# Graph attention and a gated FFN on one core: W1 loaded a block sooner, part of the first FFN product among the last values, odd low parts on VectorE, the last output in other banks

## The chip, the cores and the metric

One core of a Trainium2 chip runs the whole program. The metric is the device time of one execution in microseconds, the median of several. Engines are named as the profile names them: PE (TensorE), DVE (VectorE), ACT (ScalarE), POOL (GpSimd), SP (the queue that issues nearly all DMAs).

## The reference, cut to what matters

```python
# x: 3327 x 256, padded to 3328 = 26 tiles of 128; adj: 3327 x 3327, sparse
n = layernorm(x)
scores = where(adj.T, (n @ Wq.T) @ (n @ Wk.T).T, -1e30)
x = x + where(adj.T, softmax(scores, axis=1), 0) @ (n @ Wv.T)
h = layernorm(x)
probs, idx = top_k(softmax(h @ router_w.T), 2)      # 64 experts, capacity 256
...                                                 # rank of each token in its expert's queue
y = gelu(h @ w1.T + b1, approximate=False) @ w2.T + b2   # the same w1 (1024 x 256), w2 for every expert
out = x + y * (sum of the gates of the picks that fit)
```

## The kernel before

All matrix products are made of float32 operands split into a high and a low part; each product is three matmuls (high by high, high by low, low by high). A high part is a copy by ACT, a low part is a subtraction on DVE or POOL.

**Attention.** Queries go in 13 blocks of 256. In a block the keys go in 13 units of 256. A unit's way is: `scores` on PE (12 matmuls), `mask` on DVE, which adds a mask that ACT made from the edges (`make_mask`) and writes to a slot of a ring of 17; `keep_max` on DVE. When a block's 13 units are through, PE turns the maxima (`turn_max`), DVE reduces them (`maximum`), PE spreads them (`spread_max`). Then for each unit: `shift` (DVE, three of 13 on POOL) subtracts the maximum, `exps` on ACT takes the exponential twice (once rounded into `pT_hi`, once in full into the slot), `probs_lo` on POOL writes the low part `pT_lo`, and `values` on PE (12 matmuls) adds to the block's sums in two banks. `pT_hi` and `pT_lo` have three buffers, so ACT's `exps` of a unit waits for the values of three units before.

The program is software-pipelined by a step number s, one unit a step: at step s PE does the scores of unit s and then the values of unit s-16, ACT and POOL the exponentials and low part of unit s-14. Each engine runs its own list in order and waits on semaphores. Blocks 0 to 12 hold units 0 to 168. Behind unit 168 there are no more scores: PE has the values of units 153 to 168 alone, and they wait for ACT, DVE and POOL.

Beside that, for each finished block: `residual` and `moments` (DVE), `second_norm` (POOL), `normalise` (ACT), `turn_xhat` (PE), `router_hi` (ACT), `router_lo` (DVE), `logits` (PE), `take_logits` (DVE), and every third block the gates. The normalised block goes to DRAM by `store_xhatT`.

**FFN.** W1 is loaded in four pieces (`load_w1`) into the space of the edges: three into the half that held block 11's, the last into block 12's. `w1_hi` (ACT) and `w1_lo` (POOL) split them into the space of the keys that are done with. They stand in the steps of the last block from its tenth unit on. W2 goes the same way through four slots of the ring. Then for each block b: `hidden(b)` (48 matmuls in four pairs p), `gelu` and `hidden_hi` (ACT), `hidden_lo` (DVE), `output(b)` (48 matmuls), `result(b)` (DVE: add b2, multiply by the gate, add the residual), and a store. `hidden(b+1)` stands before `output(b)`. The four pairs of `hidden` write the two score banks, `max_ps` and `shift_ps`; `output` writes the two banks of the attention sums, and `last_output` too, after `result` of the block before has read them.

Of the kernel before, what the change touches and what calls it, by code (L numbers as in the profile page):

```python
# [6 lines left out]
ALU = mybir.AluOpType  # L7
# [19 lines left out]
def build(nc, x, edges, Wq, Wk, WvT, router_wT, w1T_in, b1, w2T_in, b2, out):  # L27
# [21 lines left out]
    with ExitStack() as ctx:  # L49
# [106 lines left out]
        y_ps = attn_ps  # L156

# [53 lines left out]
        probs_split = sem("probs_split")  # L211
        values_done = sem("values_done")
# [51 lines left out]

        block = ctx.enter_context(nc.Block())

        @block.sync
        def _(sp):
# [37 lines left out]
            load_residual(0)  # L306
            for b in range(1, BLOCKS):
                if b + 1 < BLOCKS:
                    if b > 1:
                        sp.wait_ge(masks, UNITS * (b - 1))  # L310
                    else:
                        sp.wait_ge(first_masks, UNITS)
                    load_edges(b + 1)
                if b >= 2:
                    store_x1(b - 2)
                load_residual(b)
                if b >= 2:
                    store_xhatT(b - 2)

# [13 lines left out]

            def load_w2(p):
                sp.wait_ge(probs_split, FREE[p] - RING + 1)
                sp.dma_start(pair_slot[p], w2T_in[2 * p * P:(2 * p + 2) * P].rearrange("(f p) d -> p f d", p=P)) \
                    .then_inc(w2_in[p], 16)

            def load_final(b):
                sp.wait_ge(probs_split, ALL - UNITS + b + 1)  # L340
# [36 lines left out]
        def _(pool):  # L377
# [87 lines left out]
            for s in range(UNITS, ALL + SHIFT_AT):  # L465
                step(s)
            w1_lo(FP - 1)
            for p in range(FP):
# [3 lines left out]
                if p == 0:  # L472
                    second_norm(BLOCKS - 1)

        @block.tensor
        def _(pe):
# [69 lines left out]
            def values(h):  # L546
                c, u = divmod(h, UNITS)
                pe.wait_ge(probs_split, h + 1)
# [46 lines left out]

            pe.wait_ge(consts_made, 5)
# [19 lines left out]
            def step(s):  # L616
# [26 lines left out]

            def hidden(b):
                at = (b + 1) % 2
                pe.wait_ge(xhatT_in[at], 32 * (b // 2 + 1))
                for p in range(FP):
                    if b == 0:
                        pe.wait_ge(w1_split, p + 1)
                    at_least(pe, gelu_done, FP * (b - 1) + p + 1)  # L650
                    for i in range(2):
                        f = slice((2 * p + i) * P, (2 * p + i + 1) * P)
                        for k in range(KC):
                            mm = split_product(hidden_ps[p][:, i * B:(i + 1) * B], (w1T[0][:, k, f], w1T[1][:, k, f]),
                                               (qT_hi[:, at, k], qT_lo[:, at, k]), k == 0, k == KC - 1)
                    mm.then_inc(hidden_ready, 1)
# [17 lines left out]
            def last_output(b):  # L674
                pe.wait_ge(y_taken, 2 * b)
# [3 lines left out]
                for t, p in pairs:  # L679
                    pe.wait_ge(hidden_split, FP * b + p + 1)  # L680
                    for f in (2 * p, 2 * p + 1):
                        cols = slice(t * P, (t + 1) * P)
                        mm = split_product(y_ps[t][:, 0:D], (hT_hi[:, f, cols], hT_lo[:, f, cols]),
# [5 lines left out]
            hidden(0)  # L689
            for b in range(BLOCKS - 1):  # L690
                hidden(b + 1)
# [12 lines left out]
        def _(act):  # L704
# [92 lines left out]
            def step(s):  # L797
# [9 lines left out]
                if u == 9 and b >= 2:  # L807
                    router_hi(b - 2)
# [56 lines left out]
        def _(dve):  # L865
# [296 lines left out]
            def step(s):  # L1162
# [19 lines left out]
                if u == 9 and c >= 0:  # L1182
                    router_lo(c)
                if u == 12 and c >= 0:
# [5 lines left out]
            for s in range(UNITS, ALL + SHIFT_AT):  # L1190
                step(s)
            last = len(BATCHES) - 1
# [7 lines left out]
            def result(b):  # L1200
                dve.wait_ge(final_in[b], 16)
                for t in range(2):
                    m = 2 * b + t
                    if b < BLOCKS - 1:
                        dve.wait_ge(hidden_used, FP * (b + 1))
                    else:
                        dve.wait_ge(hidden_used, FP * b + (t + 1) * (FP // 2))
# [53 lines left out]
            result(BLOCKS - 1)  # L1261
# [35 lines left out]
```

## Time and profile before

| | |
|---|---|
| median of 3 runs | 735.26 us (732.03 to 735.71) |
| the profiled execution: time, span | 735.74 us, 734.0 us |
| PE busy | 708.3 us, 97% of the span |
| DVE, ACT, POOL busy | 68%, 56%, 43% |
| the longest waits of PE after the start | 4.4 us for POOL's low part; 2.7 us for DVE's `block_max` |

PE's busy time says where the bound is, and its waits say what is left to win. A line of the profile such as `L478` can be that of a helper: `split_product` makes all products but the values, so the tile names tell which product it is. In the FFN the tiles have the names of the space that they reuse: W1's parts are called `xnT_hi` and `xnT_lo`, the hidden activations `v_hi` and `v_lo`.

### The profile page before, as it was taken

The numbers are of one execution on the slowest core, as the hardware profiler recorded it, in microseconds if no ns is written. First come the engines' busy times: TensorE is split into PE (matmuls) and PEld (weight loads), VectorE is DVE, ScalarE is ACT, GpSimd is POOL, SyncE is SP. The second block draws the span as 40 slices with busy tenths as digits, with TensorE's granted clock in tenths as the row PEclk, the third lists the DMA queues.
The fourth block names the chain that finished last, engine by engine and source line by source line (L and its number), as shares of the span: only waits on it lengthen the run. The fifth ranks groups of instructions, "written<-read, shape, count | busy, mean of one in ns | idle before, by whom it ended". The sixth has DMA issues, their size and how long they took to land.

```text
span 734.0 us, 15337 instructions
## 1 busy us (share of the span) xinstructions
PE 708.3 (97%) x5962; PEld 702.6 (96%) x5962; DVE 495.9 (68%) x932; ACT 408.9 (56%) x774; POOL 315.3 (43%) x333
## 2 busy tenths in 40 slices
PE   4999999999999999999999999999978999999996
PEld 3999999999999999999999999999977999999996
DVE  4688666676767878777878777788847456365443
ACT  4653656565565646565655656465647665555442
POOL 5442556464555646464645546464657600000000
PEclk9999999999999999999999999999989999999999
DMA  9101010202020110102020201100055431212200
GB/s 293 55 2 63 1 48 30 77 29 77 16 90 17 55 50 24 69 29 77 30 77 15 91 15 52 55 26 32 18 157 161 132 127 44 87 62 70 87 29 29
DMA packets 28152, 45.81 MB, mean 62 GB/s; under 512 B 3504, under 2 KB 16432, under 8 KB 28080
## 3 DMA queue, kind: packets, MB, share of 16 engines
q1 hardware_dynamic: 27264, 44.25, 18.2%
q8 instruction: 47, 0.77, 0.4%
q10 hardware_dynamic: 816, 0.59, 0.3%
q14 instruction: 25, 0.20, 0.1%
HBM read 31.20 MB, written 13.63 MB: 61 GB/s over the span
## 4 chain that ended last, share of the span: by engine, by line
PE 87%; issue 4%; DVE 3%; POOL 3%; ACT 2%; DMA 1%; SPq 0%; DVEq 0%; POOLq 0%; ACTq 0%
PE score_ps L478 11%; PE score_ps L480 11%; PE score_ps L479 11%; PE attn_ps L556 10%; PE attn_ps L558 10%; PE attn_ps L557 10%; PE attn_ps L478 4%; PE attn_ps L479 4%; PE attn_ps L480 4%; POOL pT_lo L432 1%; PE max_ps L535 1%; DMA ring<-in_x 1%; PE q_ps L480 1%; PE q_ps L479 1%; PE q_ps L478 1%
## 5 line engine op out<-in xcount | busy, mean ns | idle before, releaser
L432 POOL TENSOR_TENSOR pT_lo<-ring,pT_hi 128x512 fp32r<-128x512 f32 x169 | 219.2, 1298 | 229.7 <-ACT ring L776 229.0
L775 ACT ACTIVATE pT_hi<-ring 128x512 fp32r<-128x512 f32 x169 | 106.2, 628 | 202.2 <-DVE ring L968 121.9
L478 PE MATMUL score_ps<-qT_hi,xnT_hi 128*128 128x256 f32 x780 | 217.9, 279 | 0.0
L479 PE MATMUL score_ps<-qT_lo,xnT_hi 128*128 128x256 f32 x780 | 216.8, 278 | 0.0
L480 PE MATMUL score_ps<-qT_hi,xnT_lo 128*128 128x256 f32 x780 | 216.7, 278 | 0.0
L556 PE MATMUL attn_ps<-v_hi,pT_hi 128*128 128x258 f32 x676 | 197.0, 291 | 7.4 <-POOL pT_lo L432 5.8
L557 PE MATMUL attn_ps<-v_lo,pT_hi 128*128 128x256 f32 x676 | 191.3, 283 | 0.0
L558 PE MATMUL attn_ps<-v_hi,pT_lo 128*128 128x258 f32 x676 | 191.2, 283 | 0.0
L903 DVE TENSOR_TENSOR ring<-score_ps,no_edge 128x512 f32<-128x512 f32 x169 | 116.5, 689 | 108.7 <-PE score_ps L480 92.8
L478 PEld LDWEIGHTS score_ps<-qT_hi,xnT_hi 128*128 128x128 f32 x780 | 147.0, 188 | 0.0
L479 PEld LDWEIGHTS score_ps<-qT_lo,xnT_hi 128*128 128x128 f32 x780 | 146.7, 188 | 0.0
L480 PEld LDWEIGHTS score_ps<-qT_hi,xnT_lo 128*128 128x128 f32 x780 | 146.7, 188 | 0.0
L556 PEld LDWEIGHTS attn_ps<-v_hi,pT_hi 128*128 128x128 f32 x676 | 128.3, 190 | 8.8 <-POOL pT_lo L432 8.2
L557 PEld LDWEIGHTS attn_ps<-v_lo,pT_hi 128*128 128x128 f32 x676 | 129.1, 191 | 0.0
L558 PEld LDWEIGHTS attn_ps<-v_hi,pT_lo 128*128 128x128 f32 x676 | 128.6, 190 | 0.0
L776 ACT ACTIVATE ring<-ring 128x512 f32<-128x512 f32 x169 | 104.0, 615 | 0.0
L739 ACT ACTIVATE no_edge<-edges_sb 128x512 bf16<-128x512 uint8 x156 | 95.9, 615 | 4.4 <-DVE ring L903 4.4
L968 DVE TENSOR_TENSOR ring<-ring,shift_ps 128x512 f32<-128x512 f32 x133 | 89.9, 677 | 1.8 <-PE shift_ps L543 1.8
L921 DVE TENSOR_TENSOR max_ps<-ring,max_ps 128x512 f32<-128x512 f32 x130 | 89.9, 691 | 1.6
L869 DVE TENSOR_TENSOR v_lo<-ring,v_hi 128x512 fp32r<-128x512 f32 x52 | 36.6, 707 | 70.2 <-ACT v_hi L711 70.2
L478 PE MATMUL attn_ps<-xnT_hi,v_hi 128*128 128x256 f32 x208 | 59.5, 286 | 2.7 <-DVE block_max L1208 2.7
L711 ACT ACTIVATE v_hi<-ring 128x512 fp32r<-128x512 f32 x52 | 32.8, 632 | 49.6 <-PE attn_ps L480 48.3
(145 smaller groups left out, 1066.6 us busy)
## 6 DMA issues: line engine op xcount, KB each, us to landing
edges_sb<-in_edges SPq DMA_DIRECT2D x13, 832.0 KB, 4.5
x<-in_x SPq DMA_DIRECT2D x13, 256.0 KB, 2.7
x_out<-x SPq DMA_DIRECT2D x13, 256.0 KB, 2.0
xhatT_out<-rT_hi SPq DMA_DIRECT2D x13, 256.0 KB, 2.1
xhatT_out<-rT_lo SPq DMA_DIRECT2D x13, 256.0 KB, 2.3
qT_hi<-xhatT_out SPq DMA_DIRECT2D x13, 256.0 KB, 2.8
qT_lo<-xhatT_out SPq DMA_DIRECT2D x13, 256.0 KB, 3.0
ring<-x_out SPq DMA_DIRECT2D x13, 256.0 KB, 3.0
```

Source lines behind the costliest of these rows:

```text
L432: g.tensor_tensor(pT_lo[:, h % 3], slot(h), pT_hi[:, h % 3], ALU.subtract).then_inc(probs_split, 1)
L478: pe.matmul(out_ps, lhs[0], rhs[0], start=start, stop=False)
L479: pe.matmul(out_ps, lhs[0], rhs[1], start=False, stop=False)
L480: return pe.matmul(out_ps, lhs[1], rhs[0], start=False, stop=stop)
L556: pe.matmul(attn_ps[t][:, 0:VW], hi, v_tiles[0][:, m], start=(m == 0), stop=False)
L557: pe.matmul(attn_ps[t][:, 0:D], hi, v_tiles[1][:, m, 0:D], start=False, stop=False)
L558: mm = pe.matmul(attn_ps[t][:, 0:VW], lo, v_tiles[0][:, m], start=False, stop=(m == TILES - 1))
L739: a.activation(no_edge[:, s % 2], edges_sb[:, at:at + W], ACT.Copy, bias=NO_EDGE, scale=-NO_EDGE) \
L775: a.activation(pT_hi[:, h % 3], slot(h), ACT.Exp).then_inc(exp_hi_out, 1)
L776: a.activation(slot(h), slot(h), ACT.Exp).then_inc(exp_out, 1)
L903: v.tensor_tensor(slot(s), score_ps[s % 2][:], no_edge[:, s % 2], ALU.add).then_inc(masked, 1)
L921: v.tensor_tensor(max_ps[:], slot(s), so_far, ALU.max).then_inc(max_seq, 1)
```

## The change

W1's first three pieces and the first normalised block are issued by SP in the loop of block 12, ahead of that block's residual. In the last block the low parts of the odd units are made by DVE, with a semaphore of their own; POOL's other low parts (W1's last piece, three of W2's) move in between. The first two pairs of `hidden(0)` stand before the values of the last block's first unit. `turn_xhat`, `router_hi`, `router_lo` and `logits` of block 11 stand later among the steps. The last output goes to the two score banks, and `last_result` adds gate times b2 to the residual ahead of it.

```diff
+        last_y_ps = hidden_ps[0:2]
...
+        def split_on_dve(h):
+            c, u = divmod(h, UNITS)
+            return c == BLOCKS - 1 and u % 2 == 1
...
 # sync
+                if b == BLOCKS - 1:
+                    load_xhatT(0)
+                    for p in range(FP - 1):
+                        load_w1(p)
                 load_residual(b)
                 if b >= 2:
                     store_xhatT(b - 2)
...
-            load_xhatT(0)
-            for p in range(FP):
-                load_w1(p)
+            load_w1(FP - 1)
...
 # gpsimd, step
-                if 0 <= s - SHIFT_AT < ALL:
-                    probs_lo(s - SHIFT_AT)
+                h = s - SHIFT_AT
+                if 0 <= h < ALL and not split_on_dve(h):
+                    probs_lo(h)
                 if b == BLOCKS - 1 and UNITS - FP < u:
                     w1_lo(u - (UNITS - FP) - 1)
+                if b == BLOCKS and u == 4:
+                    w1_lo(FP - 1)
+                if b == BLOCKS and u in (8, 10, 12):
+                    w2_lo(u // 2 - 4)
...
-            w1_lo(FP - 1)
-            for p in range(FP):
...
-                if p == 0:
-                    second_norm(BLOCKS - 1)
+            w2_lo(FP - 1)
+            second_norm(BLOCKS - 1)
...
 # tensor
+            def hidden(b, p):
+                at = (b + 1) % 2
+                pe.wait_ge(xhatT_in[at], 32 * (b // 2 + 1))
+                if b == 0:
+                    pe.wait_ge(masked, ALL)
+                    pe.wait_ge(w1_split, p + 1)
...
-                if u == 8 and b >= 2:
+                if u == (8 if b < BLOCKS else 10) and b >= 2:
                     turn_xhat(b - 2)
-                if u == 11 and b >= 2:
+                if u == 11 and 2 <= b < BLOCKS:
                     logits(b - 2)
+                if s == ALL + UNITS:
+                    logits(BLOCKS - 2)
+                if s == ALL + 3:
+                    hidden(0, 0)
+                    hidden(0, 1)
...
             def last_output(b):
-                pe.wait_ge(y_taken, 2 * b)
+                pe.wait_ge(gelu_done, FP * b + 2)
...
-            hidden(0)
+            hidden(0, 2)
+            hidden(0, 3)
...
 # vector
+            def probs_lo(h):
+                dve.wait_ge(exp_out, h + 1)
+                lo(pT_lo[:, h % 3], slot(h), pT_hi[:, h % 3]).then_inc(dve_split, 1)
...
+                if split_on_dve(h - 1):
+                    probs_lo(h - 1)
...
+            def last_result(b):
+                dve.wait_ge(final_in[b], 16)
+                for t in range(2):
+                    m = 2 * b + t
+                    v.scalar_tensor_tensor(out=final(b)[:, t], in0=b2_sb[:], scalar=gates[:, m:m + 1],
+                                           in1=final(b)[:, t], op0=ALU.mult, op1=ALU.add).then_inc(y_taken, 1)
+                for t in range(2):
+                    m = 2 * b + t
+                    dve.wait_ge(y_taken, m + 1)
+                    dve.wait_ge(hidden_used, FP * b + (t + 1) * (FP // 2))
+                    v.scalar_tensor_tensor(out=final(b)[:, t], in0=last_y_ps[t][:, 0:D], scalar=gates[:, m:m + 1],
+                                           in1=final(b)[:, t], op0=ALU.mult, op1=ALU.add).then_inc(out_ready, 1)
```

SP's list in block 12, before (`x_out` is a block's sums to DRAM, `x<-in_x` a residual, `xhatT_out` the store of a normalised block, `edges_sb<-in_w1T` W1, `ring<-in_w2T` W2):

```order
L299 DMA x_out<-x 128x512 [waits attn_taken]
L294 DMA x<-in_x 128x2x256 [waits xhat_ready,x1_stored]
L304 DMA xhatT_out<-rT_hi 128x512 [waits router_split]
L304 DMA xhatT_out<-rT_lo 128x512
L328 DMA qT_hi<-xhatT_out 128x512 [waits xhatT_stored,scores_ready]
L328 DMA qT_lo<-xhatT_out 128x512
L332 DMA edges_sb<-in_w1T 128x2x256 [waits masks] x4
L336 DMA ring<-in_w2T 128x2x256 [waits probs_split] x4
```

and now:

```order
L315 DMA x_out<-x 128x512 [waits attn_taken]
L330 DMA qT_hi<-xhatT_out 128x512 [waits xhatT_stored,scores_ready]
L330 DMA qT_lo<-xhatT_out 128x512
L334 DMA edges_sb<-in_w1T 128x2x256 [waits masks] x3
L310 DMA x<-in_x 128x2x256 [waits xhat_ready,x1_stored]
L320 DMA xhatT_out<-rT_hi 128x512 [waits router_split]
L320 DMA xhatT_out<-rT_lo 128x512
L334 DMA edges_sb<-in_w1T 128x2x256 [waits masks]
L356 DMA ring<-in_w2T 128x2x256 [waits probs_split] x4
```

Three pieces of W1 now stand ahead of the two waits for block 10's norm and router, one piece behind them.

POOL's list from W1's third low part on, before (`pT_lo` is a unit's low part, `rstd` and `shift` the second norm, `xnT_lo<-edges_sb` W1's low part, `xnT_lo<-ring` W2's):

```order
L463 TENSOR_TENSOR xnT_lo<-edges_sb,xnT_hi 128x2x256
L432 TENSOR_TENSOR pT_lo<-ring,pT_hi 128x512 x6
L437 TENSOR_TENSOR rstd<-var_eps,minus_half 128x2
L439 TENSOR_TENSOR shift<-minus_mean,rstd 128x2
L432 TENSOR_TENSOR pT_lo<-ring,pT_hi 128x512 x8
L463 TENSOR_TENSOR xnT_lo<-edges_sb,xnT_hi 128x2x256
L471 TENSOR_TENSOR xnT_lo<-ring,xnT_hi 128x512
```

and now:

```order
L486 TENSOR_TENSOR xnT_lo<-edges_sb,xnT_hi 128x2x256
L450 TENSOR_TENSOR pT_lo<-ring,pT_hi 128x512 x3
L486 TENSOR_TENSOR xnT_lo<-edges_sb,xnT_hi 128x2x256
L450 TENSOR_TENSOR pT_lo<-ring,pT_hi 128x512
L455 TENSOR_TENSOR rstd<-var_eps,minus_half 128x2
L457 TENSOR_TENSOR shift<-minus_mean,rstd 128x2
L450 TENSOR_TENSOR pT_lo<-ring,pT_hi 128x512
L491 TENSOR_TENSOR xnT_lo<-ring,xnT_hi 128x512
L450 TENSOR_TENSOR pT_lo<-ring,pT_hi 128x512
```

The second norm of block 11 stands behind the low part of the last block's unit 4 in both; the low parts of units 1, 3 and 5 are gone from the row.

PE's list where the last block's values begin, before (`attn_ps` is the values, the first of them with two waits):

```order
L557 MATMUL attn_ps<-v_lo,pT_hi 128x256
L558 MATMUL attn_ps<-v_hi,pT_lo 128x258
L556 MATMUL attn_ps<-v_hi,pT_hi 128x258 [waits attn_taken,probs_split]
L557 MATMUL attn_ps<-v_lo,pT_hi 128x256
L558 MATMUL attn_ps<-v_hi,pT_lo 128x258
```

and now (`score_ps<-qT_hi,xnT_hi` is the first FFN product):

```order
L580 MATMUL attn_ps<-v_lo,pT_hi 128x256
L581 MATMUL attn_ps<-v_hi,pT_lo 128x258
L501 MATMUL score_ps<-qT_hi,xnT_hi 128x256 [waits w1_split,masked,xhatT_in1]
L502 MATMUL score_ps<-qT_lo,xnT_hi 128x256
L503 MATMUL score_ps<-qT_hi,xnT_lo 128x256
```

24 matmuls of `hidden(0)` stand between the last values of block 11 and the first of block 12.

## Rows read from the trace of the kernel before

**Rows 1.** The page's first part: busy us, share of the span, instructions.

```profile
PE 708.3 (97%) x5962; PEld 702.6 (96%) x5962; DVE 495.9 (68%) x932; ACT 408.9 (56%) x774; POOL 315.3 (43%) x333
```

**Rows 2.** Waits, whole program: who waits for whom, total us, times, longest.

```profile
ACT xnT_hi L711 <- DMA edges_sb<-in_w1T: 6.9, 1, 6.9
...
PE attn_ps L556 <- POOL pT_lo L432: 5.8, 4, 4.4
...
PE attn_ps L478 <- DVE block_max L1208: 2.7, 1, 2.7
...
PE attn_ps L556 <- DVE x L980: 1.5, 2, 1.1
...
PE route_ps L567 <- ACT xhat L782: 0.7, 1, 0.7
```

**Rows 3.** PE in stretches: length, busy (matmuls), granted clock, DMA share, GB/s.

```profile
543.46:549.40 5.94, 5.94 (x32) 0.50 0.43 133
...
723.39:727.00 3.61, 3.60 (x17) 0.53 0.23 77
...
555.00:556.00 1.00, 1.00 (x10) 1.00 0.79 270
```

**Rows 4.** SP's DMA issues in order of time: start, us, form.

```profile
512.38 0.32 SPq L299 DMA_DIRECT2D x_out<-x  x1
...
535.55 7.94 SPq L332 DMA_DIRECT2D edges_sb<-in_w1T  x4
```

**Rows 5.** DMA issues grouped: count, size of one, median us to landing.

```profile
edges_sb<-in_w1T SPq DMA_DIRECT2D x4, 256.0 KB, 4.4
```

**Rows 6.** ACT in order of time ahead of its W1 wait.

```profile
532.39 0.58 ACT L711 ACTIVATE rT_hi<-route_ps 128x512 fp32r<-128x512 f32 x1
```

**Rows 7.** PE in order of time, 538 to 579 us.

```profile
538.76 0.28 PE L480 MATMUL score_ps<-qT_hi,xnT_lo 128*128 128x256 f32 x1
...
554.84 0.36 PE L556 MATMUL attn_ps<-v_hi,pT_hi 128*128 128x258 f32 x1 [1.06 <-DVE x L980]
...
566.48 0.39 PE L556 MATMUL attn_ps<-v_hi,pT_hi 128*128 128x258 f32 x1 [0.82 <-POOL pT_lo L432]
...
573.99 0.39 PE L556 MATMUL attn_ps<-v_hi,pT_hi 128*128 128x258 f32 x1 [0.22 <-POOL pT_lo L432]
...
578.40 0.28 PE L478 MATMUL score_ps<-qT_hi,xnT_hi 128*128 128x256 f32 x1
```

**Rows 8.** DVE in order of time where a block's last unit is masked.

```profile
499.78 0.69 DVE L903 TENSOR_TENSOR ring<-score_ps,no_edge 128x512 f32<-128x512 f32 x1 [0.94 <-PE score_ps L480]
...
500.98 0.68 DVE L919 TENSOR_TENSOR block_max<-ring,max_ps 128x512 f32<-128x512 f32 x1
```

**Rows 9.** POOL and ACT in order of time, the last block's values.

```profile
556.94 3.90 POOL L432 TENSOR_TENSOR pT_lo<-ring,pT_hi 128x512 fp32r<-128x512 f32 x3 [1.48 <-ACT ring L776]
...
562.41 1.09 ACT L782 ACTIVATE xhat<-x,shift,rstd 128x256 f32<-128x256 f32 x2 [1.12 <-POOL shift L439]
...
563.93 0.62 ACT L775 ACTIVATE pT_hi<-ring 128x512 fp32r<-128x512 f32 x1
...
573.87 0.63 ACT L775 ACTIVATE pT_hi<-ring 128x512 fp32r<-128x512 f32 x1 [0.61 <-PE attn_ps L558]
```

**Rows 10.** DVE grouped by line and form: busy us, mean ns; idle before.

```profile
L869 DVE TENSOR_TENSOR v_lo<-ring,v_hi 128x512 fp32r<-128x512 f32 x52 | 36.6, 707 | 70.2 <-ACT v_hi L711 70.2
...
L1077 DVE TENSOR_TENSOR cand<-rev,best 128x384 f32<-128x384 f32 x4 | 5.4, 1356 | 0.0
...
L1067 DVE TENSOR_TENSOR cand<-cand,rev 128x384 f32<-128x384 f32 x4 | 2.2, 553 | 0.0
```

**Rows 11.** PE and DVE in order of time, the program's end.

```profile
730.56 0.28 PE L480 MATMUL attn_ps<-xnT_hi,v_lo 128*128 128x256 f32 x1
...
730.88 0.42 DVE L1208 TENSOR_TENSOR block_max<-attn_ps,b_sb 128x256 f32<-128x256 f32 x1 [0.40 <-PE attn_ps L480]
731.34 0.48 DVE L1210 SCALAR_TENSOR_TENSOR ring<-block_max,gates,ring 128x256 f32<-128x256 f32 x1
```

More of the change, by code:

```diff
@@ L211, in build @@
         probs_split = sem("probs_split")
+        dve_split = sem("dve_split")
         values_done = sem("values_done")
@@ L263, in shifts_by_dve, with wait_probs @@
             return DVE_SHIFTS * c + u + 1 - sum(i <= u for i in pool_shifts(c))
+        def split_on_dve(h):
+            c, u = divmod(h, UNITS)
+            return c == BLOCKS - 1 and u % 2 == 1
+        def wait_probs(engine, h):
+            c, u = divmod(h, UNITS)
+            on_dve = (u + 1) // 2 if c == BLOCKS - 1 else 0
+            if split_on_dve(h):
+                engine.wait_ge(dve_split, on_dve)
+            else:
+                engine.wait_ge(probs_split, h + 1 - on_dve)
         block = ctx.enter_context(nc.Block())
@@ L304, in store_xhatT @@
                     sp.dma_start(half[c], part[:].bitcast(F32).rearrange("p k b -> p (k b)")).then_inc(xhatT_stored, 16)
[L306 to L318, printed above, removed]
             def load_xhatT(b):
@@ L332, in load_w1 @@
                 sp.dma_start(w1nat[p], w1T_in[:, p * B:(p + 1) * B].rearrange("(k p) f -> p k f", p=P)).then_inc(w1_in[p], 16)
+            load_residual(0)
+            for b in range(1, BLOCKS):
+                if b + 1 < BLOCKS:
+                    if b > 1:
+                        sp.wait_ge(masks, UNITS * (b - 1))
+                    else:
+                        sp.wait_ge(first_masks, UNITS)
+                    load_edges(b + 1)
+                if b >= 2:
+                    store_x1(b - 2)
+                if b == BLOCKS - 1:
+                    load_xhatT(0)
+                    for p in range(FP - 1):
+                        load_w1(p)
+                load_residual(b)
+                if b >= 2:
+                    store_xhatT(b - 2)
             def load_w2(p):
@@ L463, in w1_lo, with w2_lo @@
                 g.tensor_tensor(w1T[1][:, :, pair], w1nat[p], w1T[0][:, :, pair], ALU.subtract).then_inc(w1_split, 1)
-            for s in range(UNITS, ALL + SHIFT_AT):
-                step(s)
-            w1_lo(FP - 1)
-            for p in range(FP):
+            def w2_lo(p):
                 pool.wait_ge(w2_hi_out, p + 1)
@@ L471, in _ @@
                 g.tensor_tensor(w2T[1][:, pair], pair_slot[p], w2T[0][:, pair], ALU.subtract).then_inc(w2_split, 1)
-                if p == 0:
-                    second_norm(BLOCKS - 1)
+            for s in range(UNITS, ALL + SHIFT_AT):
+                step(s)
+            w2_lo(FP - 1)
+            second_norm(BLOCKS - 1)
         @block.tensor
@@ L594, in ranks @@
                 mm.then_inc(ranks_ready, 1)
+            def hidden(b, p):
[4 more added lines that the diff above has]
+                    pe.wait_ge(w1_split, p + 1)
+                at_least(pe, gelu_done, FP * (b - 1) + p + 1)
+                for i in range(2):
+                    f = slice((2 * p + i) * P, (2 * p + i + 1) * P)
+                    for k in range(KC):
+                        mm = split_product(hidden_ps[p][:, i * B:(i + 1) * B], (w1T[0][:, k, f], w1T[1][:, k, f]),
+                                           (qT_hi[:, at, k], qT_lo[:, at, k]), k == 0, k == KC - 1)
+                mm.then_inc(hidden_ready, 1)
             pe.wait_ge(consts_made, 5)
@@ L642, in _ @@
                 values(s - DEPTH)
[L644 to L656, printed above, removed]
             def output(b):
@@ L688, in _ @@
             last = len(BATCHES) - 1
-            hidden(0)
+            hidden(0, 2)
+            hidden(0, 3)
             for b in range(BLOCKS - 1):
-                hidden(b + 1)
+                for p in range(FP):
+                    hidden(b + 1, p)
                 if b == 0:
@@ L806, in step @@
                     normalise(b - 2)
-                if u == 9 and b >= 2:
+                if u == (9 if b < BLOCKS else 11) and b >= 2:
                     router_hi(b - 2)
@@ L1181, in step @@
                     moments(c)
-                if u == 9 and c >= 0:
+                if split_on_dve(h - 1):
+                    probs_lo(h - 1)
+                if u == (9 if b < BLOCKS else 12) and c >= 0:
                     router_lo(c)
-                if u == 12 and c >= 0:
+                if u == 12 and 0 <= c < BLOCKS - 2:
                     take_logits(c)
@@ L1191, in _ @@
                 step(s)
+            take_logits(BLOCKS - 2)
             last = len(BATCHES) - 1
@@ L1260, in _ @@
                     result(b - 1)
-            result(BLOCKS - 1)
+            last_result(BLOCKS - 1)
 def kernel(**inputs):
```

11 lines of the change are left out of this document (4 added, 7 removed).

## The prediction, made before the changed kernel was run

> **What bounds the kernel now.** I read the page's busy times first: PE is busy 97% of the span [rows 1], so only its stops, its clock and what lies behind its last matmul can be won. The list of waits names the stops [rows 2]: 4.4 us for POOL's low part, once, and 1.4 us more in three shorter ones (5.8 in all); 2.7 us for DVE's `block_max`, at the end; 1.1 us for DVE's residual; 0.7 us for the normalised block. The stretches tell the second cost of the two long ones [rows 3]: PE came back from the 4.4 us stop at a granted clock of 0.50, that is 1.2 GHz, for 5.94 us, and from the 2.7 us stop at a mean of 0.53 over 3.61 us; behind the 1.1 us stop it was 1.00 (2.4 GHz).
>
> The 4.4 us stop has its cause on ACT. ACT reached W1's first high part at 532.39 + 0.58 = 532.97 [rows 6] and stood 6.9 us for W1's DMA [rows 2], which SP issued at 535.55 [rows 4] and which takes 4.4 us to land [rows 5]. Masks and exponentials stood behind it, and PE stopped at 538.76 + 0.28 = 539.04 [rows 7].
>
> **W1 a block sooner.** SP's first DMA of block 12 that stays ahead of W1 went out at 512.38 [rows 4]. Behind it now come two loads of the normalised block 0 and three of W1, all with waits that block 11 fulfils. At 0.32 us an issue, as there, W1 starts by 514 and has landed by 519, 14 us before ACT wants it. So ACT's stop goes. The residual and the stores behind are not delayed: their waits came later anyway. The fourth piece waits for block 12's last mask (a unit behind 533 twice, so about 537 by estimate) and is wanted some ten microseconds later.
>
> What goes on PE: 4.4 us of stop, and of the 5.94 us at half clock the half, 3.0. Sum 7.4. What is late next, at the same place:
> - `turn_max` behind the last unit's maximum. DVE's mask begins 499.78, its `block_max` ends 501.66 [rows 8], so 1.9 us behind the mask, which itself starts some 0.4 after the last score matmul's start (its 0.28 [rows 7] and 0.1 until the next engine moves, below). PE has one unit of values to fill 2.3 us. A unit costs 1.47: three units from 573.99 to 578.40 [rows 7]. I take 0.7 us of stop.
> - The low part of block 11's last unit. POOL has W1's low parts in between, each 1.3 us like the low parts (three in 3.90 [rows 9]). I take 0.65; nothing if POOL is a step ahead, 1.3 if it starts one W1 part later.
>
> Net 7.4 - 1.35 = 6.05.
>
> **The first FFN product among the values.** 24 matmuls, two units' worth, move from behind the values to before the last block's first one. They are no new work. They cover the 1.1 us stop at 554.84 [rows 7]: DVE's residual needs the same time as before, and PE now has two units' worth, 2.9 us, to do in it. Gain 1.1. Their own waits, W1's first two low parts, are fulfilled: ACT makes the first at 533 and the others a unit apart, POOL follows by a low part and its own 1.3, so the second is there about 541 by estimate; PE asks for it three units' values behind 539 and a few router matmuls, about 547. If that cover failed, the 1.1 would come back, no more.
>
> **The last block's values.** Before, from 554.84 to 578.40 [rows 7] is 23.6 us, of which 13 units at 1.47 are 19.1; the rest is two small router steps of PE and the stops, 1.4 + 0.7 by label [rows 2] and about 0.1 to restart after each.
>
> Three buffers set the pace. ACT may begin a unit's exponentials when the values three units before have ended: it began at 573.87, where PE had ended at 573.99 - 0.22 = 573.77, so 0.1 later [rows 7, 9], or 0.3 after PE could go on. From there to PE's start through POOL it is 566.48 - 563.93 = 2.55 [rows 7, 9]. Together 2.85, and PE needs two units, 2.94. So the chain just keeps up, with POOL and better with DVE, whose subtraction takes 0.7 [rows 10] against 1.3.
>
> But one place does not keep up, and the change leaves it there. ACT's `normalise` stands between the exponentials of units 5 and 6, and waits for POOL's second norm, which stands behind the low part of unit 4. Before, that low part ended at 556.94 + 3.90 = 560.84, ACT stopped 1.12 us for the norm until 562.41, did it, did a part of W2, began unit 6's exponentials at 563.93, and PE began unit 6 at 566.48 [rows 7, 9]: 5.64 us. Now: unit 4's low part ends 2.85 us after unit 1's values; 5.64 more makes 8.5. PE has units 2 to 5 to do, 4 times 1.47 or 5.9. So PE stops 2.6 us before unit 6; 2.0 if the norm runs without DVE beside it. Before, `turn_xhat` lay in this gap; it now stands behind it, so the stops that were three small ones become one. I take 2.4, plus 0.2 for slips elsewhere and 0.1 for the restart. Before lost 2.1 by label, about 0.5 in restarts, and 0.3 to 0.4 in small gaps without a label. Gain 0.3, between -0.7 and +1.0.
>
> **Odd low parts on DVE.** No row of before has this operation. The nearest is the FFN's low part, same shape, both inputs in SBUF: 0.707 us [rows 10]. The upper bound: with POOL busy beside it a DVE operation on two SBUF inputs waits. Two of one shape in the routing steps took 1.356 and 0.553 [rows 10], 0.8 more for the one that falls into POOL's low parts. So between 0.7 and 0.7 + 1.3. Nothing below 0.7 is thinkable, since POOL's 1.3 that goes is not on the path twice. I take 0.7 to 1.5, which the chain has room for: 2.85 - 1.3 + 0.7 = 2.25, or 3.05 at 1.5, of 2.94 that PE gives.
>
> The Trainium skill (SBUF — State Buffer, "Who interferes with whom") says that a VectorE instruction with two SBUF inputs contends with a GpSimd instruction that reads SBUF, and that whoever comes first holds the shared port for its whole instruction. The trace agrees in the 1.356 against 0.553. By it the sum would take the upper end of the bounds, and POOL would wait too; that is the second rival below.
>
> **The end.** Before, `last_output` waited for the result of the block before: PE stopped 2.7 until 723.39 and its last matmul starts 730.56 [rows 2, 3, 11]. Now it writes banks that `gelu` has left two pairs before, and of its hidden parts, which follow each other like the pairs of the output, the last is needed only 3.5 us after its start. So 2.7 goes, and of 3.61 us at 0.53 of the clock the 1.7 that was lost. Behind the last matmul DVE did an addition and a multiply-add, ending 731.82 [rows 11]; the addition, 0.45 from 730.88 to 731.34, goes, since gate times b2 is added before. DVE has time for that: two operations of 0.48 behind the result of block 11, while PE still has 4 us to do. Gain 2.7 + 1.7 + 0.45 = 4.85.
>
> **The sum.** 6.05 + 1.1 + 0.3 + 4.85 = 12.3. The profiled execution took 735.74 us, 1.74 more than its span; 735.74 - 12.3 = 723.4. The median of the three runs is 735.26, half a microsecond less, which I leave as noise.
>
> **The rivals.**
> - *The clock falls in the new stop.* 2.4 us lies near the 2.7 that made it fall at the end, and far above the 1.1 that did not. Then about 3.5 us at half clock follow, 1.7 lost: 725.1. Against it: the new stop is the shorter. The Trainium skill (TensorE: Matmul & The Clock Gate, "HAM oscillation — how this bites in real kernels") tells that a wait between batches of matmuls can throttle the next batch; the 0.50 and 0.53 agree.
> - *DVE and POOL hold each other up.* Six odd low parts and the even ones between them slip by up to 0.8 each. PE's margin on the even path is only 0.1, so six slips of 0.8 reach it: 4.8, 728.2. For it: 1.356 against 0.553. Against: low parts of neighbouring units lie 1.47 apart, so a low part of 1.3 on POOL is nearly through when DVE's begins.
> - *No stop before unit 6*, because the norm comes sooner: 2.4 less, 721.0. The order of POOL's list speaks against it.
> - *W1 is no sooner where it matters*: SP held up behind another wait. Then only the end and the 1.1 are won: 735.74 - 5.95 = 729.8. I see no such wait.
> - *Slower: the values run at 1.2 GHz.* If the stops come every second unit, the clock stays at 0.50 through the last block's values. A unit then takes up to 2.94; 13 units lose 19.1, which makes 742.5. It decides from 12.3 / 1.47, that is 8.4 units at the low clock. Behind the first stop of this stretch the clock stayed at 1.00 [rows 3].
>
> **How the numbers follow.** Forecast, clock kept: 723.4, chance 0.50, itself good to 2 us either way. Clock falls: 0.23. DVE and POOL: 0.10. No stop: 0.11. W1 no sooner: 0.03. Slower: 0.02. Something unseen within the noise: 0.01. The range goes from 719.8, the no-stop case with the better bounds, to 727.5, which holds the clock case and part of the port case. A measurement here tells a change of about 0.5%, 3.7 us, from none: faster means under 731.6. That is all but the slower case and a part of the unseen: 0.95, 0.03, 0.02.
>
> **What would show it.** In the changed profile ACT has no wait for W1's DMA, and PE runs through 539 to 543. PE stops once, about 2.4 us, before the seventh unit of the last block's values, with ACT waiting on POOL's norm ahead of it. DVE's low parts of odd units take 0.7 to 1.5 us. The last 48 matmuls follow the ones before without a stop at 2.4 GHz, and one DVE operation follows the last matmul. Wrong would be: a stop on the first FFN product, stops at every other unit, or a low clock at the end.

## The result and the profile after

The changed kernel takes 724.05 us, the median of five executions (722.03 to 724.07); the kernel before, run beside it, took 734.74 (732.03 to 735.71). The ratio is 0.9852, with an interval of 0.9836 to 0.9867: 1.5% faster. Forecast was 723.4, in a range from 719.8 to 727.5. The profiled execution took 722.03 us, with a span of 720.2.

The page's first part, as in [rows 1]:

```profile
PE 701.8 (97%) x5962; PEld 696.8 (97%) x5962; DVE 500.4 (69%) x938; ACT 409.4 (57%) x774; POOL 309.1 (43%) x327
```

The waits of the whole program (who waits for whom, total us, times, longest), as in [rows 2]:

```profile
PE attn_ps L579 <- POOL pT_lo L450: 3.3, 3, 2.3
...
PE max_ps L558 <- DVE block_max L953: 0.9, 2, 0.6
PE attn_ps L579 <- DVE x L1014: 0.5, 1, 0.5
```

ACT's wait of 6.9 us for W1's DMA is gone from the list, and so are PE's 4.4 us for a low part, its 2.7 us for `block_max` at the end, 1.1 us of the residual and 0.7 us for the normalised block. One stop of 2.3 us is left (the longest of the 3.3). SP issues three pieces of W1 at 512.47, 23 us ahead of the 535.55 of [rows 4]:

```profile
512.47 1.45 SPq L334 DMA_DIRECT2D edges_sb<-in_w1T  x3
```

The stretch of [rows 7], with all labelled stops of PE between 535 and 582 us (start, us, form; the label in brackets is the idle time ahead and what ended it), the first of the FFN matmuls that stand among the values (546.35), the last block's first value (549.09) and the first FFN matmul behind the values (572.25):

```profile
539.58 0.66 PE L558 MATMUL max_ps<-ident,block_max 128*128 128x128 f32 x4 [0.65 <-DVE block_max L953]
544.81 0.39 PE L579 MATMUL attn_ps<-v_hi,pT_hi 128*128 128x258 f32 x1 [0.64 <-POOL pT_lo L450]
...
546.35 0.28 PE L501 MATMUL score_ps<-qT_hi,xnT_hi 128*128 128x256 f32 x1
...
549.09 0.28 PE L579 MATMUL attn_ps<-v_hi,pT_hi 128*128 128x258 f32 x1
...
555.33 0.39 PE L579 MATMUL attn_ps<-v_hi,pT_hi 128*128 128x258 f32 x1 [0.36 <-POOL pT_lo L450]
560.75 0.39 PE L579 MATMUL attn_ps<-v_hi,pT_hi 128*128 128x258 f32 x1 [2.28 <-POOL pT_lo L450]
...
572.25 0.28 PE L501 MATMUL max_ps<-qT_hi,xnT_hi 128*128 128x256 f32 x1
```

The cause of the 2.28, on POOL and ACT, as in [rows 9]:

```profile
553.56 1.72 POOL L450 TENSOR_TENSOR pT_lo<-ring,pT_hi 128x512 fp32r<-128x512 f32 x1 [1.32 <-PE attn_ps L581]
555.23 1.15 POOL L455 TENSOR_TENSOR rstd<-var_eps,minus_half 128x2 f32<-128x2 f32 x1
...
556.69 1.09 ACT L812 ACTIVATE xhat<-x,shift,rstd 128x256 f32<-128x256 f32 x2 [1.85 <-POOL shift L457]
```

Unit 4's low part, POOL's second norm, ACT's `normalise`, and only then unit 6's exponentials: the chain that the prediction named. ACT itself stood 1.85 us for the norm, and PE's stop of 2.28 follows from that.

The end, as in [rows 3] (PE in stretches: length, busy (matmuls), granted clock, DMA share, GB/s) and [rows 11] (DVE in order of time):

```profile
711.69:715.30 3.61, 3.61 (x33) 1.00 0.00 0
```

```profile
717.61 0.48 DVE L1257 SCALAR_TENSOR_TENSOR ring<-score_ps,gates,ring 128x256 f32<-128x256 f32 x1 [0.93 <-PE score_ps L503]
```

The last product starts at 711.69 with no stop: 33 matmuls in 3.61 us where [rows 3] had 17, and one DVE operation stands behind it instead of two.

### The profile page after: what moved, and what is told of

Same layout as the page of the kernel before. It is cut to its first block, busy times and chain, and to the rows that moved or that the text cites. A ratio compares the mean times of both kernels' runs of the same rounds, so it can differ in the third digit from the quotient of the medians.

```text
span 720.2 us, 15371 instructions
## 1 busy us (share of the span) xinstructions
PE 701.8 (97%) x5962; PEld 696.8 (97%) x5962; DVE 500.4 (69%) x938; ACT 409.4 (57%) x774; POOL 309.1 (43%) x327
## 4 chain that ended last, share of the span: by engine, by line
PE 89%; POOL 4%; DVE 3%; issue 3%; ACT 1%; DMA 1%; SPq 0%; DVEq 0%; POOLq 0%; ACTq 0%
PE score_ps L501 12%; PE score_ps L503 12%; PE score_ps L502 12%; PE attn_ps L579 11%; PE attn_ps L581 10%; PE attn_ps L580 10%; PE attn_ps L501 4%; PE attn_ps L502 4%; PE attn_ps L503 4%; POOL pT_lo L450 1%; DMA ring<-in_x 1%; PE q_ps L503 1%; PE q_ps L502 1%; PE q_ps L501 1%; PE route_ps L598 1%
## 5 line engine op out<-in xcount | busy, mean ns | idle before, releaser
L450 POOL TENSOR_TENSOR pT_lo<-ring,pT_hi 128x512 fp32r<-128x512 f32 x163 | 211.8, 1299 | 226.8 <-ACT ring L806 224.9
L501 PE MATMUL attn_ps<-xnT_hi,v_hi 128*128 128x256 f32 x192 | 54.3, 283 | 0.1
```

The costliest lines, as they stand in the source:

```text
L450: g.tensor_tensor(pT_lo[:, h % 3], slot(h), pT_hi[:, h % 3], ALU.subtract).then_inc(probs_split, 1)
L501: pe.matmul(out_ps, lhs[0], rhs[0], start=start, stop=False)
```

## The balance of the two profiles

The two profiled executions differ by 735.74 - 722.03 = 13.7 us; 12.3 were forecast. 1.5 us of that lie ahead of all that was changed. The granted clock does not show it, the counts of matmuls do. PE in stretches near the start, before and then after:

```profile
16.00:18.00 2.00, 2.00 (x11) 1.00 1.26 251
18.00:20.00 2.00, 2.00 (x12) 1.00 0.92 324
```

```profile
16.00:18.00 2.00, 2.00 (x14) 1.00 1.14 245
18.00:20.00 2.00, 2.00 (x20) 1.00 0.84 341
```

Eleven or twelve matmuls in 2 us are little more than half of the twenty at full speed: before, PE came to full speed behind 20 us, after, about 18. The first stop that both kernels have behind this, on the same product, tells the sum. Before and after:

```profile
44.20 0.39 PE L478 MATMUL attn_ps<-pT_hi,xnT_hi 128*128 128x256 f32 x1 [0.41 <-DVE xnT_lo L869]
```

```profile
42.69 0.38 PE L501 MATMUL attn_ps<-pT_hi,xnT_hi 128*128 128x256 f32 x1 [0.40 <-DVE xnT_lo L899]
```

44.20 - 42.69 = 1.51 us. In the five profiles of the changed kernel (this one and the four further down) this row starts anywhere between 42.69 and 43.98, and in one of its variants at 44.37, so it is chance and no work of the change. I call it the mark below, and compare profiles by their span less the mark: before 734.0 - 44.20 = 689.8, changed 720.2 - 42.69 = 677.5, a difference of 12.3. In medians the change is worth less, 734.74 - 724.05 = 10.7: the changed kernel's usual execution has a fall of the clock that this profile does not have, as the later ones show.

## The experiments

All times are medians, against the kernel before in the same group of runs: 734.61 (731.07 to 735.86) for the first four, 734.31 (732.23 to 736.9) for the next four, 731.52 (one execution) for the last three.

**W1 alone.** The kernel before, with one edit:

```diff
                 load_residual(b)   # in the loop of block 12, ahead of it:
+                if b == BLOCKS - 1:
+                    load_xhatT(0)
+                    for p in range(FP - 1):
+                        load_w1(p)
```

> The kernel before with one part of the change: the normalised block 0 and W1's first three pieces are issued by SP in the loop of block 12. Theory (the gains stand side by side): ACT's 6.9 us wait for W1's DMA goes, with it PE's 4.4 us stop and the 5.94 us at half clock, less some 1.3 us of two short stops that come in its place; 6 us faster than before, 728.7 from a median of 734.7. The 1.1 us stop for DVE's residual, the stops at the second norm and the end stay as before. Rival (the parts lean on each other: with all low parts on POOL the last block's values cannot use an earlier W1): PE loses at least half of it again in the last block's values, 731.5 or more, and the stops for POOL's low parts there sum to 4 us or more, where before they were 1.4.

Measured 728.76 (727.65 to 728.81), ratio 0.9922 (0.9895 to 0.9948). Its stops, PE in order of time:

```profile
539.89 0.66 PE L537 MATMUL max_ps<-ident,block_max 128*128 128x128 f32 x4 [0.64 <-DVE block_max L921]
545.13 0.39 PE L558 MATMUL attn_ps<-v_hi,pT_hi 128*128 128x258 f32 x1 [0.65 <-POOL pT_lo L434]
547.88 0.35 PE L558 MATMUL attn_ps<-v_hi,pT_hi 128*128 128x258 f32 x1 [1.06 <-DVE x L982]
...
716.44 0.38 PE L480 MATMUL attn_ps<-xnT_hi,v_hi 128*128 128x256 f32 x1 [2.69 <-DVE block_max L1210]
```

The earlier load is worth 5.85 us by itself, the largest term, and it brings the stops of 0.64 and 0.65 with it. The residual's 1.06 and the end's 2.69 stay, as they should, and in this profile the clock falls behind the 2.69:

```profile
717.00:719.00 2.00, 2.00 (x13) 0.59 0.40 133
```

The rival is out: in the last block's values POOL's low parts stop PE for 0.35, 0.82 and 0.20 us, the 1.4 of before.

**The old end.** The changed kernel, with `last_output` again in the banks of the attention sums and the two operations behind it:

```diff
-                pe.wait_ge(gelu_done, FP * b + 2)
+                pe.wait_ge(y_taken, 2 * b)
```

> The changed kernel with the end of the one before: the last output goes to the banks of the attention sums, waits for the result of the block before, and DVE adds b2 and then multiplies. Theory: the end costs 2.7 us of stop, 1.7 us of half clock and 0.45 us of addition again, 4.8 us slower than the changed kernel, 728.9 from 724.05; the clock behind the stop is 0.50 to 0.55 of full. Rival (the output stops anyway for DVE's last low part, so the banks win only the addition): within 1.5 us of the changed kernel.

Measured 728.43 (724.25 to 730.07), ratio 0.991 (0.9877 to 0.9942): 4.4 above the changed kernel. The stop is back, but the expected low clock behind it is not in this profile. PE's row, and the stretch behind it:

```profile
717.05 0.39 PE L501 MATMUL attn_ps<-xnT_hi,v_hi 128*128 128x256 f32 x1 [2.69 <-DVE block_max L1242]
```

```profile
717.00:719.00 2.00, 1.95 (x16) 1.00 0.27 94
```

The low clock stands behind the stop before unit 6 instead, which is 2.26 us in this execution and left the clock at full in the changed kernel's first profile. So neither stop has a fixed price. Span less mark is 726.1 - 43.83 = 682.3, which is 3.2 above the changed kernel's profiles with the same fall (679.1, further down): the stop of 2.69 and the addition of 0.45, with nothing for the clock. The five executions lie 5.8 us apart, with mean clocks from 0.990 to 1.000, so the 4.4 of the medians mixes executions with more and with fewer falls.

**All low parts on POOL.** The changed kernel, with POOL's list as before:

```diff
-            return c == BLOCKS - 1 and u % 2 == 1
+            return False
```

> The changed kernel with all low parts of the last block on POOL, and POOL's list there as before (W1's last piece and W2's low parts behind the values). Theory (one chain by way of the second norm sets the stretch, wherever the odd low parts are made): total within 1 us of the changed kernel, 723 to 725; the one stop before unit 6 becomes two or three shorter ones with about the same sum, 2 to 3 us, and so the clock falls in fewer executions. Rival (POOL was the bound of the last block's values, DVE's help is what gains): at least 3 us slower than the changed kernel, 727 or more.

Measured 724.07 (722.93 to 725.2), ratio 0.9859 (0.983 to 0.9888): the changed kernel's time. The labelled stops in its profile from 555 us on:

```profile
558.91 0.38 PE L578 MATMUL attn_ps<-v_hi,pT_hi 128*128 128x258 f32 x1 [0.45 <-POOL pT_lo L450]
561.72 0.39 PE L578 MATMUL attn_ps<-v_hi,pT_hi 128*128 128x258 f32 x1 [1.10 <-POOL pT_lo L450]
579.34 0.36 PE L500 MATMUL score_ps<-qT_hi,xnT_hi 128*128 128x256 f32 x1 [1.61 <-ACT ring L868]
```

The pace of POOL alone costs no stop at every other unit. It trades the one long stop for shorter ones, the last because W2's low parts come late and hold up `gelu`. By span less mark this profile, 723.4 - 44.37 = 679.0, is 1.5 above the changed kernel's first; that the medians are equal is explained below by the clock. So the move to DVE gains nothing that the medians show, and the rival, that POOL's pace was the bound, is out.

**The first FFN product behind the values again.**

```diff
-                if s == ALL + 3:
-                    hidden(0, 0)
-                    hidden(0, 1)
```

> The changed kernel with the first two pairs of the first FFN product back behind the last block's values. Theory: the stop for DVE's residual before the last block's first values comes back, 1.1 us as in the kernel before, and nothing else: 725.1 from 724.05. Rival (the 24 matmuls also gave ACT, DVE and POOL the head start without which the last block's values starve): 2.5 us or more slower, with new stops at units 1 to 5 of the last block.

Measured 726.02 (725.16 to 726.82), ratio 0.9885 (0.9857 to 0.9914): 2.0 above the changed kernel, where 1.1 was expected. The residual's stop returns with the length it had:

```profile
548.90 0.36 PE L579 MATMUL attn_ps<-v_hi,pT_hi 128*128 128x258 f32 x1 [1.06 <-DVE x L1011]
```

The clock falls behind its stop before unit 6 (2.26). Against the changed kernel's profiles that have this fall too (further down, 679.1 by span less mark) it stands at 725.0 - 43.99 = 681.0, so 1.9 more: 1.06 the residual, some 0.3 two stops of 0.26 and 0.37 in place of one of 0.36; the last half microsecond has no label, and stays open. The rival's 2.5 and its new stops at units 1 to 5 did not come.

**No stop before unit 6.** The changed kernel with two entries of ACT's list moved:

```diff
-                if u == 6 and b >= 2:
+                if u == (6 if b < BLOCKS else 7) and b >= 2:
                     normalise(b - 2)
-                if b == BLOCKS and u in (4, 6, 8, 10):
-                    w2_hi(u // 2 - 2)
+                if b == BLOCKS and u in (2, 3):
+                    w2_hi(2 * u - 4)
+                    w2_hi(2 * u - 3)
```

> The changed kernel with two entries of ScalarE's list in the last turn moved: block 11's normalise one unit later (behind unit 6's exponentials instead of ahead of them), and W2's four high parts at units 2 and 3, where ScalarE idles, instead of at 4, 6, 8 and 10. Theory: the stop of 2.28 us before unit 6 is the wait of ScalarE's normalise for GpSimd's second norm, so with the normalise behind, it goes, at most 0.6 left, and with it the fall of the clock that the slower executions of the changed kernel show: 719.7 in an execution without a fall (722.03 - 2.3), median 720, and the executions lie closer together than the changed kernel's 2.0. Rival 1: the stop is made by the three probability buffers and GpSimd's slow low parts (1.72 instead of 1.27 us), not by the norm: a stop of 1.5 or more stays there, 723 and above. Rival 2: the stop goes but the spread stays, since it comes from the prologue: median 721.7, still 2 us between executions.

Measured 720.14 (718.96 to 721.75), ratio 0.9807 (0.9781 to 0.9834). Between 553 and 573 us the profile has one labelled stop of PE left:

```profile
559.59 0.39 PE L579 MATMUL attn_ps<-v_hi,pT_hi 128*128 128x258 f32 x1 [0.26 <-POOL pT_lo L450]
```

So `normalise`, with the parts of W2 beside it, made the stop, and not the three buffers. The edit moved both at once; how they share the stop is read from ACT's rows in the changed kernel's profile and not shown by a run: the wait and `normalise` take 1.85 + 1.0 us ahead of unit 6's exponentials, the part of W2 0.52. Span less mark is 719.3 - 43.90 = 675.4, 2.1 below the changed kernel's first profile. The spread between executions is 2.8, not smaller than the changed kernel's; that part of the theory missed, as rival 2 said, while its median of 720 came. The median fell by more than the 2.1, as the changed kernel's usual execution has the fall of the clock as well.

**Smoother still.** That kernel, with two units of values ahead of `turn_max` and `spread_max` in the last turn, one more shift ahead of `maximum`, and W1's third low part two units later:

```diff
+                early = b == BLOCKS and u < 2
+                if early:
+                    values(s - DEPTH)
                 if u == 0 and b <= BLOCKS:
                     turn_max(b - 1)
```

> The kernel of e5_no_stop with three more edits in the turn behind the last block's scores: the values of two units stand ahead of the transposes of block 12's maximum on TensorE, the shift of one more unit ahead of that maximum on VectorE, and W1's third low part on GpSimd is made two units later. Theory: the stop of 0.65 us on block_max goes, since TensorE has two units of values to do meanwhile, and the 0.64 on GpSimd's low part of block 11's last unit as well, both without a fall of the clock: 1.2 to 1.4 below e5_no_stop, 718.5. Rival: later units then wait for the maximum instead (their shifts start behind it), the same stop further back: within 0.4 of e5_no_stop.

Measured 719.1 (718.39 to 719.94), ratio 0.9794 (0.9771 to 0.9817): 1.0 below the kernel above, where 1.2 to 1.4 was expected. PE has no stop between 540 and 550, and the maximum gives back a part later:

```profile
552.72 0.39 PE L581 MATMUL attn_ps<-v_hi,pT_hi 128*128 128x258 f32 x1 [0.39 <-DVE pT_lo L905]
```

This is the fastest version of the study: 2.1% below the kernel before, and 5.4 us below the changed kernel's 724.49 of the same group.

**A longer stop.** The changed kernel, with W2's third and fourth high parts at unit 6, ahead of that unit's exponentials:

```diff
-                if b == BLOCKS and u in (4, 6, 8, 10):
-                    w2_hi(u // 2 - 2)
+                if b == BLOCKS and u == 4:
+                    w2_hi(0)
+                if b == BLOCKS and u == 6:
+                    for p in range(1, FP):
+                        w2_hi(p)
```

> The changed kernel with W2's third and fourth high parts moved from units 8 and 10 to unit 6 of the last turn, behind block 11's normalise and the second high part and ahead of unit 6's exponentials: 2 copies of 0.52 us more in the stop before unit 6. Theory: the stop grows from 2.28 to 3.3 us, and the clock behind it falls in every execution instead of in some, so 725.1 (724.05 + 1.05) in all, with no execution below 723.5. Rival 1: the fall of the clock in the changed kernel's slower executions is not behind this stop: executions stay 2 us apart, 723.1 to 725.1. Rival 2: the copies fill ScalarE's time behind the stop with nothing lost, as the probability buffers hold enough: 724.0.

Measured 724.72 (723.3 to 726.64), ratio 0.987 (0.9842 to 0.9898). The stop grew as worked out, and this execution kept its clock behind it:

```profile
562.39 0.39 PE L579 MATMUL attn_ps<-v_hi,pT_hi 128*128 128x258 f32 x1 [3.30 <-POOL pT_lo L450]
```

```profile
562.00:564.00 2.00, 1.60 (x13) 1.00 0.32 85
564.00:566.00 2.00, 2.00 (x19) 1.00 0.49 177
```

The theory that the longer stop always loses the clock is refuted: 3.30 us kept it where 2.26 lost it. Two of the four executions are below 723.7 and two above 725.7. Copies added ahead of the exponentials cost their full time, so rival 2 falls too: span less mark is 721.9 - 43.28 = 678.6, 1.1 above the first profile.

**The changed kernel again.** No edit: four more profiles of the same program.

> The changed kernel itself, once more, for a profile of an execution in which the clock falls. Theory: 724.05 median, 722.0 to 724.1; where the profiled execution is a slower one, the granted clock is under 0.75 in the 4 us behind the stop before unit 6, with the stop again 2.2 to 2.4. Rival: a slower execution has its low clock in the prologue (before 25 us) and full clock behind that stop.

Measured 724.49 (724.11 to 724.92), ratio 0.9865 (0.9842 to 0.9888). Its profiled execution took 724.92. The stop, and PE behind it:

```profile
562.05 0.39 PE L579 MATMUL attn_ps<-v_hi,pT_hi 128*128 128x258 f32 x1 [2.25 <-POOL pT_lo L450]
```

```profile
562.00:564.00 2.00, 1.95 (x12) 0.71 0.46 110
564.00:566.00 2.00, 2.00 (x11) 0.50 0.45 161
566.00:568.00 2.00, 2.00 (x18) 0.94 0.49 131
```

Here the clock falls. The changed kernel's first profile, behind its stop of 2.28, had kept it:

```profile
562.00:564.00 2.00, 2.00 (x19) 1.00 0.65 239
564.00:566.00 2.00, 2.00 (x19) 1.00 0.45 131
```

Span less mark is 723.1 - 43.98 = 679.1 against 677.5: the price is 1.6 us.

> The changed kernel itself, for a profile of one of its commonest executions, which take 724.05 to 724.11 at a mean clock of 0.995. Theory A: both the prologue's first matmuls and the four microseconds behind the stop before unit 6 are at the low clock in them. Theory B: the prologue alone (as in e3_lows_on_pool, whose profile has 0.995 with the low clock between 14 and 21 us only), and the clock behind the stop is full. An execution at 722.0 to 722.8 or at 724.9 tells neither.

> The same kernel and the same two theories as e9_changed_third, a further execution: at 0.995 of mean clock, the low clock stands in the prologue and behind the stop (A) or in the prologue alone (B).

> The same kernel and the same two theories as e9_changed_third, a further execution: at 0.995 of mean clock, the low clock stands in the prologue and behind the stop (A) or in the prologue alone (B).

Measured 722.33, 724.08 and 722.37. The second one is of the common kind, mean clock 0.995. It settles the question for theory A; near its start, the stop, and behind it:

```profile
16.00:18.00 2.00, 2.00 (x11) 0.50 1.20 259
```

```profile
561.25 0.48 PE L579 MATMUL attn_ps<-v_hi,pT_hi 128*128 128x258 f32 x1 [2.26 <-POOL pT_lo L450]
```

```profile
562.00:564.00 2.00, 2.00 (x11) 0.50 0.86 262
564.00:566.00 2.00, 2.00 (x16) 0.80 0.29 89
```

The other two had the low clock near the start alone and 1.00 behind stops of 2.26 and 2.27; the first of them:

```profile
561.07 0.39 PE L579 MATMUL attn_ps<-v_hi,pT_hi 128*128 128x258 f32 x1 [2.26 <-POOL pT_lo L450]
```

```profile
562.00:564.00 2.00, 2.00 (x19) 1.00 0.81 260
```

Span less mark is 722.3 - 43.17 = 679.1 with the fall, and 677.6 twice without, as in the two profiles above. Of the changed kernel's twelve executions, timed or profiled, four took 722.03 to 722.75 and eight 724.05 to 724.92. In the five that were profiled, the two of the upper group have the fall and the three of the lower have not; for the other seven it is inferred from their times.

## Why the prediction came out as it did

- **W1 a block sooner, with the first FFN product among the values: right.** Forecast 6.05 + 1.1 = 7.15 us. From the mark to the last block's first values it was 554.84 - 44.20 = 510.64 before; now 549.09 - 42.69 = 506.40, of which 2.74 are the 24 moved matmuls (546.35 to 549.09). That is 6.98. The two stops that were to be late next were forecast at 0.7 and 0.65 and are 0.65 and 0.64. Alone, the load measured 5.85 in medians against the 6.05. The product taken out alone cost 1.9 to 2.0, more than the 1.1, and half a microsecond of that is open.
- **The last block's values: right in place and cause.** One stop before unit 6, 2.4 forecast, 2.28 measured, made by ACT's `normalise` behind POOL's norm, with a part of W2; the fifth experiment showed it by removing it. From 549.09 to 572.25 is 23.16, against 23.56 before: 0.4 gained, 0.3 forecast.
- **DVE's low parts: mis-sized.** The six took 0.69, 0.68, 0.95, 0.82, 1.72 and 1.41 us, where 0.7 to 1.5 was taken. The 0.8 between the two was read from 1.356 against 0.553 in [rows 10], but the 1.356 is a mean of four: three operations of 1.62 or 1.63 that begin in a low part of POOL, and one of 0.56 that does not. So an operation that met POOL lost some 1.06 in the kernel before already. POOL and DVE there, together and apart:

```profile
286.42 1.29 POOL L432 TENSOR_TENSOR pT_lo<-ring,pT_hi 128x512 fp32r<-128x512 f32 x1 [0.27 <-ACT ring L776]
```

```profile
286.50 1.62 DVE L1077 TENSOR_TENSOR cand<-rev,best 128x384 f32<-128x384 f32 x1
...
620.84 0.56 DVE L1077 TENSOR_TENSOR cand<-rev,best 128x384 f32<-128x384 f32 x1
```

The sum also left out that POOL waits: unit 4's low part took 1.72 instead of 1.3, with DVE's `rest<-cand,picked`, two SBUF inputs, beside it (553.57 to 554.12). The norm stands behind that low part, so by the chain above these 0.4 us are in the stop before unit 6. The slowest of DVE's, and the operation of POOL that it began in:

```profile
563.61 1.30 POOL L491 TENSOR_TENSOR xnT_lo<-ring,xnT_hi 128x512 fp32r<-128x512 f32 x1
```

```profile
563.74 1.72 DVE L899 TENSOR_TENSOR pT_lo<-ring,pT_hi 128x512 fp32r<-128x512 f32 x1 [1.23 <-ACT ring L806]
```

DVE's ended 0.55 behind POOL's, and so did the other three that were slowed (0.54 or 0.55); three operations of POOL that were slowed ended 1.15 or 1.16 behind one of DVE's. The Trainium skill (SBUF — State Buffer, "Who interferes with whom") has whoever issues first hold the shared port. The trace agrees in six of these seven; at 553.56 against 553.57 it does not tell which was first. The second rival thus had the mechanism and was low in its 0.8, but six slips that reach PE did not come: PE has one small stop of 0.36 beside the long one.
- **The end: right.** From the values' end to the last operation of DVE it was 731.34 - 578.40 = 152.94, now 717.61 - 572.25 = 145.36. Less the 2.74 that moved ahead: 4.84, forecast 4.85. Of that, some 1.7 is the fall of the clock behind the old stop, which a stop of this length does not always bring: the old end's own profile had the stop without the fall, and lost 3.2. In medians it lost 4.4. So the match to 0.01 is in part luck.
- **The step that failed is the weight of the first rival.** The forecast had the clock kept behind the new stop, with 0.50, and the fall with 0.23, because 2.4 us is less than the 2.7 that made it fall at the end. The argument from the length is wrong: 2.25 us lost it, 2.69 and 3.30 kept it. In eight of twelve executions the changed kernel has the slower time, and both of those profiled show the fall, so the rival's event is, as far as these show, the common one. Its price was well sized: 1.7 forecast, 1.6 measured.
- **Why the median still lies 0.65 from the forecast.** The profile before, from which the sum was made, had a mark of 44.20. An execution of the changed kernel with a mark like it and the fall, the one of 724.92 (43.98), answers to the rival's 725.1; the forecast without the fall, 723.4, answers to 722.03 + 1.5. The usual execution has the fall and an earlier mark, and so comes out between: a part of the agreement is this cancelling, which is luck.
- **The other rivals did not come:** W1's wait is gone (against 729.8), one stop stands before unit 6 (against 721.0), and no stretch of the values ran at the low clock but for some microseconds (against 742.5).
- **Why all low parts on POOL cost nothing in the median.** That kernel's longest stop here is 1.61 us, and its clock was 1.00 behind all of them. It loses 1.5 in stops and late work against the changed kernel without the fall, about what the changed kernel loses by the fall. That is inferred from one profile of it.

What decides whether the clock falls in a given execution stays open. The Trainium skill (TensorE: Matmul & The Clock Gate, "What's actually happening") says that the monitor's window runs freely and does not start with the kernel, so that the point of change varies from run to run. The same program with both outcomes behind stops of 2.25 to 2.28 fits that; no run here shows the window itself. In the changed kernel's five profiles the two with the fall are those with the latest marks, 43.17 and 43.98 against 42.69 to 42.99; five are too few to say that one has to do with the other, and the longer stop kept its clock at a mark of 43.28.

## What to carry to other kernels

Look for the load that an engine stands for far ahead of where TensorE stops: here issuing W1's first three pieces before two waits that they did not need was worth 5.85 us in medians by itself, more than any other part. When a stop is moved rather than removed, look in each engine's list for the entry that waits for a slow neighbour, and put it one unit later; moving `normalise` and W2's parts took 2.1 us off the profile without any new work. Price a stop of 2 to 3 us like these with the fall of the clock as likely as not, and read more than one profile before a difference of 2 us is given a cause.

## What the runs showed of the hardware

- The granted clock of TensorE behind a stop of 2.25 to 3.30 us fell from 1.00 to about 0.50 in some executions and not in others: behind 2.25 (724.92), 2.26 (724.08, and in two of the variants: the old end, and the product behind the values), 2.69 (W1 alone, and the kernel before) it did; behind 2.26 and 2.27 (722.33 and 722.37), 2.28 (722.03), 2.69 (the old end) and 3.30 (the longer stop) it did not. Behind stops of 1.06 to 1.61 us past the prologue it stayed at 1.00 in all the profiles that have them.
- The prologue's rise to full speed comes at different times in different executions, and the mark moves by up to 1.8 us: it lies at 42.59 in the smoother variant, at 44.37 in the one with all low parts on POOL. In some profiles the granted clock reads 1.00 there while matmuls come at half their rate; the count of matmuls in a stretch is then the row to go by.
- A subtraction of 128x512 took DVE 0.69 us alone and up to 1.72 where it began in an operation of POOL on SBUF; POOL's took 1.3 alone and up to 1.75 where it met one of DVE with two SBUF inputs.
